# An idle-time run of unit-matrix turns on TensorE, and hops, loads and sums put in another order, in a fused three-stage layer

**Trace summary.** The page is one execution under the profiler, slowest core; times in us unless marked ns, Lnnn a source line. Parts: engine busy times, 40 slices in busy tenths (PEclk is TensorE's granted clock), DMA queues, the critical chain, the costliest instruction groups (busy, mean ns, idle before and its releaser), DMA issues.

```text
span 606.8 us, 8471 instructions
## 1 busy us (share of the span) xinstructions
PE 565.9 (93%) x3270; PEld 492.3 (81%) x3270; DVE 397.7 (66%) x617; ACT 300.9 (50%) x511; POOL 79.0 (13%) x139
## 2 busy tenths in 40 slices
PE   2699998898999998998999979999999999999996
PEld 2699787777888786886974769999999999999995
DVE  6875979999799999635257866455545554555422
ACT  2788327736834843254567874445434543454010
POOL 5881012021002103107100000000000000000000
PEclk9889999999999999998999989999999999999999
DMA  8750123333533317199714798544445334542301
GB/s 314 289 168 2 70 70 104 105 104 105 173 105 116 127 57 212 45 327 325 256 65 125 179 261 198 134 120 117 121 136 167 115 105 133 163 122 70 100 39 70
DMA packets 52661, 85.17 MB, mean 140 GB/s; under 512 B 5147, under 2 KB 38299, under 8 KB 52494
## 3 DMA queue, kind: packets, MB, share of 16 engines
q1 hardware_dynamic: 50414, 80.44, 43.5%
q10 hardware_dynamic: 2208, 4.19, 1.8%
HBM read 42.67 MB, written 31.47 MB: 122 GB/s over the span
## 4 chain that ended last, share of the span: by engine, by line
PE 67%; DVE 23%; issue 4%; DMA 3%; ACT 2%; SPq 1%; DVEq 0%; ACTq 0%
PE acc L1389 16%; PE acc L1391 16%; PE acc L1390 16%; DVE rtmp L1091 3%; PE tp L1389 3%; PE tp L1390 3%; PE tp L1391 3%; DVE d_lo L986 3%; DVE right L1091 2%; PE side L1414 2%; DVE right L1112 2%; DVE left L1115 2%; DVE h_t L1040 2%; DMA m_nat<-in_L_attn_mask_dram 1%; PE tp L1366 1%
## 5 line engine op out<-in xcount | busy, mean ns | idle before, releaser
L1389 PE MATMUL acc<-w_hi,d_hi 128*128 128x512 f32 (+3 forms) x672 | 250.2, 372 | 12.5 <-DVE d_lo L986 8.8
L1391 PE MATMUL acc<-w_hi,d_lo 128*128 128x512 f32 (+3 forms) x672 | 242.9, 361 | 0.0
L1390 PE MATMUL acc<-w_lo,d_hi 128*128 128x512 f32 (+3 forms) x672 | 242.4, 361 | 0.0
L1389 PEld LDWEIGHTS acc<-w_hi,d_hi 128*128 128x128 f32 x672 | 127.7, 190 | 31.9 <-DVE d_lo L986 11.5
L1391 PEld LDWEIGHTS acc<-w_hi,d_lo 128*128 128x128 f32 x672 | 127.6, 190 | 19.0
L1390 PEld LDWEIGHTS acc<-w_lo,d_hi 128*128 128x128 f32 x672 | 127.9, 190 | 9.8
L754 ACT ACTIVATE kst<-side 128x512 f32<-128x512 f32 x32 | 19.1, 597 | 69.1 <-PE side L1414 68.9
L1009 DVE STREAM_TRANSPOSE dT<-q_t 128x1024 f32<-128x1024 f32 x20 | 45.6, 2279 | 5.1 <-DMA q_t<-d_t 4.5
L615 POOL TENSOR_TENSOR ltmp<-c_im,lead 128x1024 f32<-128x1024 f32 x12 | 26.1, 2175 | 171.6 <-DVE left L1115 171.6
L1391 PE MATMUL tp<-w_hi,d_lo 128*128 128x256 f32 x160 | 45.1, 282 | 0.0
L1389 PE MATMUL tp<-w_hi,d_hi 128*128 128x256 f32 x160 | 45.1, 282 | 0.0
(11 more groups left out here) (196 smaller groups left out, 853.0 us busy)
## 6 DMA issues: line engine op xcount, KB each, us to landing
q_t<-d_t SPq DMA_DIRECT2D x80, 128.0 KB, 3.4
out_dram<-h_t SPq DMA_DIRECT2D x19, 512.0 KB, 3.8
taps<-kst SPq DMA_DIRECT2D x16, 512.0 KB, 4.2
h_t<-taps SPq DMA_DIRECT2D x16, 512.0 KB, 3.3
mid_x<-h_t SPq DMA_DIRECT2D x16, 512.0 KB, 5.0
h_t<-mid_x SPq DMA_DIRECT2D x16, 512.0 KB, 4.8
m_nat<-in_L_attn_mask_dram SPq DMA_DIRECT2D x8, 512.0 KB, 7.3
w_nat<-in_L_attn_weight_dram SPq DMA_DIRECT2D x8, 512.0 KB, 5.7
```

Of the source, the lines that this page charges most:

```text
L1389: mm(dst, l_hi, r_hi, start=start, stop=False)
L1390: mm(dst, l_hi, r_lo, start=False, stop=False)
L1391: return mm(dst, l_lo, r_hi, start=False, stop=stop)
```

**Old kernel.**

| what | value |
|---|---|
| median of 3 runs | 610.27 us (609.41 to 613.34) |
| the profiled execution, its own time | 608.87 us |
| span of the profile | 606.8 us, 8471 instructions |
| mean granted TensorE clock | 0.988 |

**Computes.**

```python
def reference(x, txt, tok..., attn_w, attn_mask, gate, ffn_w, bias, lora_A, lora_B, lora_A_shared, lora_B_shared):
    # tok: an S4D kernel of 128 channels, 64 complex modes, 1024 taps, for 16 batches
    h = tok(log_dt, x, B, inv_A_real, A_imag, 1024)            # [16, 128, 1024]
    h = concatenate([h, txt], axis=1)                          # [16, 160, 1024], txt [16, 32, 1024]
    w_masked = attn_w * (mask.reshape(32, 32, 32, 32).sum(axis=(1, 3)) > 0 spread over 32x32 blocks)
    h = h + einsum('bsk,nk->bsn', layernorm(h), w_masked)      # product 1, 1024x1024
    A_eff = einsum('bn,nri->bri', gate, lora_A)                # [16, 32, 1024]
    B_eff = einsum('bn,nor->bor', gate, lora_B)                # [16, 1024, 32]
    n = layernorm(h)
    h = h + n @ ffn_w + bias + up(B_eff, down(A_eff, n)) + up(B_shared, down(A_shared, n))
    return h
```

**Modification.** TensorE turns the unit matrix 28 times into a free bank before it waits for the first mask; three steps of the weight stage change places; the statistics of tiles 0 and 1 on ScalarE are cut into parts. VectorE finishes a block's sums ahead of the next tile's split. lora_A and lora_B are loaded by GpSimd, most of lora_B three blocks earlier, and the four reorderings of lora_A are shared by GpSimd, ScalarE and VectorE. All `up_load`s follow the end of product 1, so that `hop(T1 + 1)` no longer stands behind two of them.

```diff
 # SyncE
             def up_load(s):
-                if s < NTXT - 1:
-                    sp.wait_ge(w1_free, 2 * s + 2)
-                else:
-                    sp.wait_ge(gemm_ok, T1)
+                sp.wait_ge(gemm_ok, T1)
...
-                if g == T1 - 1:
-                    for i in range(2):
-                        sp.wait_ge(up_out[i], 64)
-                    sp.wait_ge(bi_out, 32)
-                    up_load(0)
-                    up_load(1)
                 store_mid(g - 1)
...
             nat2(T1 + 3)
-            up_load(2)
+            for i in range(2):
+                sp.wait_ge(up_out[i], 64)
+            sp.wait_ge(bi_out, 32)
+            up_load(0)
             store_mid(T1 - 1)
             hop(T1 + 2)
             nat2(T1 + 4)
+            up_load(1)
             hop(T1 + 3)
             nat2(T1 + 5)
-            up_load(3)
             hop(T1 + 4)
+            up_load(2)
...
+                if g == T1 + 2:
+                    up_load(3)
 # GpSimd
             for q in range(NQ):
                 if q % QB:
                     other_factors(q)
+                if q == NQ - 3:
+                    pool.wait_ge(wave_ok, NM)
+                    pool.dma_start(bl_nat[:, 0:NLORA - 1, :, :],
+                                   lora_B[0:NLORA - 1].rearrange("n (p c) r -> p n c r", c=OPB)).then_inc(lb_in, 16)
+            pool.wait_ge(r_ok, NQ)
+            pool.wait_ge(l_ok, NQ)
+            pool.dma_start(a_nat[:, :, :], lora_A.rearrange("n (r q) i -> (n r) q i", q=NQR)).then_inc(la_in, 16)
+            pool.dma_start(bl_nat[:, NLORA - 1, :, :], lora_B[NLORA - 1].rearrange("(p c) r -> p c r", c=OPB)).then_inc(lb_in, 16)
...
-            for q in range(NQR):
-                if q == NQR - 1:
-                    pool.wait_ge(aperm_ok, 1)
-                G.tensor_copy(a_perm[q], a_nat[:, q, :].rearrange("p (k j) -> p j k", j=KC)).then_inc(aperm_ok, 1)
-            pool.wait_ge(lb_in, 16)
+            for q in (0, NQR - 1):
+                ins = G.tensor_copy(a_perm[q], a_nat[:, q, :].rearrange("p (k j) -> p j k", j=KC))
+                if q == 0:
+                    then(ins)
+                else:
+                    ins.then_inc(aperm_ok, 1)
+            pool.wait_ge(lb_in, 32)
 # ScalarE: stats(t) is now mean(t), spread(t), root(t)
             center(2)
             hi_weight(1)
+            mean(0)
+            hi_tile1(1)
             center(3)
-            hi_tile1(1)
+            spread(0)
             modes_out(0, 4, 0)
             hi_weight(2)
+            mean(1)
             center(4)
             hi_weight(3)
-            stats(0)
+            spread(1)
...
             center(7)
-            stats(1)
+            root(0)
+            root(1)
...
-                if g == T1 - 5:
-                    low_rank_loads()          # waited for r_ok, l_ok; issued a_nat and all of bl_nat
...
+                if g == T1 - 5:
+                    act.wait_ge(la_in, 16)
+                    S.activation(a_perm[2], a_nat[:, 2, :].rearrange("p (k j) -> p j k", j=KC), ACT.Copy).then_inc(aperm_ok, 1)
 # VectorE
                 elif g == 3:
                     refine(g - 1)
-                    factors(1)
+                    build(1)
+                    raw_turns(TURNS[g])
                     lo_tile1(4)
-                    sums(1)
-                    raw_turns(TURNS[g])
                     turns(TURNS[g])
                     build(2)
...
                     elif len(blocks) == 2:
+                        if blocks[0] % QB == 1:
+                            refine(g - 1)
                         build(blocks[0])
-                        refine(g - 1)
-                        factors(blocks[1])
+                        if blocks[0] % QB != 1:
+                            refine(g - 1)
                         lo_tile1(g + 1)
-                        sums(blocks[1])
+                        build(blocks[1])
                     else:
+                        if blocks[0] % QB == 1:
+                            refine(g - 1)
                         build(blocks[0])
-                        refine(g - 1)
+                        if blocks[0] % QB != 1:
+                            refine(g - 1)
...
+                    dve.wait_ge(la_in, 16)    # g == T1 - 5, behind lo_tile1(g + 1)
+                    V.tensor_copy(a_perm[1], a_nat[:, 1, :].rearrange("p (k j) -> p j k", j=KC)).then_inc(aperm_ok, 1)
 # TensorE
+            for j in range(28):
+                nc.tensor.transpose(side[1][:, 0:P], ident[:, :], ident[:, :])
             block_sums(0)
...
             weight_tile(3)
-            block_sums(6)
             pe.wait_ge(k_ev, 1)
             quarter(1, 0)
+            block_sums(6)
             weight_tile(4)
+            quarter(0, 1)
             block_sums(7)
-            quarter(0, 1)
             weight_tile(5)
...
-                    pe.wait_ge(aperm_ok, NQR)
+                    pe.wait_ge(aperm_ok, NQR - 1)
...
-                    elif g == T1 - 1:
-                        ins.then_inc(w1_free, 1)
...
-                        if k == KC - 1:
+                        if k == (KC - 3 if g == 3 else KC - 1):
                             for q in TAPS.get(g, ())[1:]:
                                 tap_products(q)
```

More of the change, by code:

```diff
@@ L216, in build_fusion_layer @@
         tr_ok, hi_ok, lo_ok = sem("tr_ok"), sem("hi_ok"), sem("lo_ok")
-        w1_free = sem("w1_free")
         gemm_ok, main_ok, acc_free = sem("gemm_ok"), sem("main_ok"), sem("acc_free")
@@ L692, in hi_tile2, with mean @@
                 S.activation(d_hi[t % 2][:, :, :], dT[:, :, :], ACT.Copy).then_inc(hi_ok, 1)
-            def stats(t):
+            def mean(t):
                 f = t % 8
@@ L702, in stats, with spread, root @@
                 then(S.activation(rest[:, :], h_t[BUF[t]][:, :], ACT.Copy, scale=-1.0 / D, accum_out=sc[:, f, 0:1]))
+            def spread(t):
+                f = t % 8
+                rest = d_t[0] if t < T1 + 2 else spare
                 then(S.activation(rest[:, :], h_t[BUF[t]][:, :], ACT.Square, bias=sc[:, f, 0:1], accum_out=sc[:, f, 1:2]))
+            def root(t):
+                f = t % 8
                 S.activation(sc[:, f, 2:3], sc[:, f, 1:2], ACT.Sqrt, bias=half_pi[:, 2:3], scale=1.0 / D)\
                  .then_inc(st_ok[t // T1], 1)
+            def stats(t):
+                mean(t)
+                spread(t)
+                root(t)
             def normal(t):
@@ L790, in _ @@
             waves(0, first=False)
[L792 to L796, removed]
             def shared_hi():
```

**Forecast.** TensorE was taken to bound the kernel, busy 565.9 of 606.8 us, with VectorE as often in the chain between roughly 60 and 260 us. Terms summed to 19 us, taken as 16: 594 us, range 588 to 601.

**Outcome.** Faster: a run takes 3.5% less time than it did.

The changed kernel takes 589.06 us (median of 4 runs, 588.44 to 589.95) against 610.07 us of the kernel before (4 runs, 609.41 to 613.34): 21.0 us less, a ratio of 0.965 with a 95% interval of 0.961 to 0.968. The profiled execution took 588.44 us, its span is 586.3 us.

What follows compares the result with a forecast made beforehand.

Steps and rivals of the forecast that it cites:

- Idle time is what bounds, and the second stage stays: Whole kernel: the change fills waits within TensorE's about 41 us of idle time; the saturated second stage stays as is.
- The weight stage: Weight stage: quarter(1, 0) ahead of the block sum fills a 2.56 us wait and holds the clock, about 2.5 plus 1.5 us.
- The turns: Start of the kernel: 28 turns fit the idle 8 us and let first transposes run at full clock, 0.5 to 1 us.
- The middle: Third tile of taps: VectorE's 3.3 us idle filled, 3 us; splitting tiles earlier cuts TensorE's 8.8 us of waits, 2.5 us.
- VectorE has the same work: Low parts of tiles: VectorE's work stays the same though a tile is split earlier, so only 2.5 us were counted.
- Gating: Gating: the wait for lora_A's copies goes and the products behind it no longer run slow, 2.9 plus 1.5 us.
- The transition: Passage to the second stage: the hop behind two up loads held the last weight splits and TensorE; 3.7 plus 1 us.
- the strongest way to the other side: VectorE and ScalarE block on lora_A's load, up loads collide with hops, warm-up delays the first block sum: 613 us.
- The sum of 19 us less 3 us for overlap: Whole kernel: terms sum to 19 us; gains overlap and some become new waits, so 16 us were taken.

**Why the prediction came out as it did, point by point.**

The main cause of the measured outcome is VectorE's new order between tiles 2 and 15 of the first stage: alone it took 9.9 of the 21.0 us off (599.94 us against 609.80; interval 7.0 to 12.1). The rest is the weight stage's order (4.2 us alone), the hops ahead of the up loads (3.9) and the loads of lora_A and lora_B (1.9). The four come to 19.8 us, and all of them together, without the turns of the unit matrix, to 21.0 (589.51 against 610.55).

**Idle time is what bounds, and the second stage stays.** Forecast from TensorE's 41 us of idle time. It held in the main: TensorE's busy time went from 565.9 to 566.1 us, the 28 turns among it, while the span fell by 20.5. Without the turns it is busy for 562.7 of 589.7 us, so of the 17.1 us that the span of that trace is shorter, 13.9 are idle time and 3.2 busy time; products that no longer run at the slow clock are part of the latter.

**The weight stage, 4 us by the quarter moved ahead of the block sum.** It held. With the weight stage's order alone the kernel took 4.2 us less, and the quarters' products kept the full clock (0.28 us each, where the kernel before has 0.42 us at a granted clock of 0.79 and 0.87). ScalarE's order, which the forecast left out, belongs to it: the low part of tile 1 was begun at 23.04 us instead of 25.14, as its split no longer stood behind a weight's centring. The two orders were not tried apart.

**The turns, 0.5 to 1 us, as the first transposes would run at the full clock.** This step failed. The first eight transposes of the first weight take 1.97 us with the turns as without, since TensorE waits 0.88 and then 2.15 us between the turns and them, and the granted clock of 15 to 20 us is 0.50:

```profile
2.84 5.77 PE L1457 MATMUL side<-ident 128*128 128x128 f32 x28 [2.84 <-POOL ident L516]
9.63 0.41 PE L1378 MATMUL acc<-msum,blocks 128*128 128x32 f32 x2 [0.88 <-DVE msum L991]
12.19 1.97 PE L1392 MATMUL tp<-ident,w_nat 128*128 128x128 f32 x8 [2.15 <-ACT w_nat L670]
...
17.47 1.94 PE L1392 MATMUL tp<-ident,w_nat 128*128 128x128 f32 x8 [1.35 <-DVE w_lo L1005]
```

Later, in the same kernel, eight transposes take 1.04 us. The transposes of the second weight, at 17.47 us, take 1.94 or 1.07 us whether the turns are there or not (1.07 in the kernel before, 1.94 in the changed kernel without turns, both values in two executions with them). With and without the turns the changed kernel takes 589.59 and 589.51 us. Put into the kernel before alone, they did take 3.2 and 3.3 us off, each time with a wait for lora_A 250 us later of 1.1 and 1.0 us instead of 2.9. The loads by GpSimd shorten that same wait, which would be why the two don't add; the link between the turns and the load is not shown.

**The middle, 3 us for VectorE's wait at the third tile of taps and 2.5 us for the tiles split earlier.** The mechanism was right but not whole, and nearly half of the size was missing: 5.5 us forecast, 9.9 measured alone. The term left out is contention with GpSimd. In the kernel before GpSimd's product began 0.2 us after a two-operand instruction of VectorE in four places, and VectorE lost each time: three products took 2.98 us instead of 1.22, VectorE's three small products of the S4D tables (its raw turns) 3.11 instead of 1.36, 7.0 us in all. The forecast said "VectorE has the same work"; its busy time fell by 5.0 us (7.0 saved, less 1.2 for the copy of lora_A that it took over and 0.85 for one product that GpSimd still slows). Moving the add of the finished tile ahead of the products in three steps, with nothing else changed, took 3.5 us off (606.32 against 609.80), which is most of the 4.4 us missing. The raw turns' 1.75 us, the filled wait of 3.3 us and the earlier splits were not tried one by one, so how the other 6.4 us divide among them is not known. The rows were there to be read before: one line of the program, one shape, sixteen products with a median of 1.22 us and a longest of 2.98.

**Gating, 2.9 us of wait and 1.5 us of clock.** The wait went to 0.93 us, as the shared factors now come last, and the clock held; in the trace 3.5 us. With only the loads and copies of lora_A and lora_B moved the kernel took 1.9 us less, within 0.9 and 3.7, so the term of 4.4 us was too large, by the new wait of 0.9 us at least. That the clock holds is not certain either: in the trace of the changed kernel without the turns the wait is 1.53 us, the granted clock falls to 0.57 behind it, and the stretch takes 21.5 us instead of 19.3.

**The transition, 3.7 us of wait and 1 us of clock.** It held: the wait is 0.4 us, and with the hops put ahead of the up loads alone the kernel took 3.9 us less. The collision of up loads and hops, part of the strongest way to the other side, is real but small in the changed kernel, where 0.6 us of the lead is given back in the second stage. With the hops alone one trace, of an unusually slow execution, has a new wait of TensorE of 1.5 us. VectorE and ScalarE held nothing up by waiting for lora_A.

**The sum of 19 us less 3 us for overlap.** The deduction failed. The stretches follow one another and each has its own last wait: 4.2, 9.3, 3.5 and 4.2 us in the two timelines, 0.6 us given back. Measured alone the parts come to 19.8 us and together to 21.0; a loss of 3 us by overlap would want parts of 24 us. The 594 us forecast lie 5 us above the 589.06 measured. Too small were the middle by 4.4 us and the weight stage's order by 0.2, and 3 us of deduction and 1.2 by which the whole exceeds the sum of its parts come on top; too large were gating by 2.5 us, the transition by 0.8 and the turns by the 0.5 that the sum gave them. So it is in part luck that 589.06 us lie inside 588 to 601, and only 1 us inside: 3.8 us of terms too large hid part of 8.8 us the other way.

**What to carry to other kernels.**

Where a stage is bound by VectorE, look at the spread of one instruction's duration, not at its mean: here a product of 2.98 us among others of 1.22 was one that ran beside GpSimd's, and the time was had back by order alone, with an instruction that reads PSUM or a short one put where GpSimd starts. Gains in stretches that follow one another, each with its own last wait, added here within the noise (19.8 and 21.0 us); a deduction for overlap wants a wait that both would fill. A lead read from two single traces is good to a microsecond or two: in kernels with the same first 50 us of program the same transposes began at 54.3 to 57.0 us. Work that is meant to keep TensorE's clock up has to reach up to the work that it is for: here quarters moved into the gap did it, turns with gaps of 0.88 and 2.15 us behind them did not.

**What was not expected of the hardware.**

Which of the two engines loses is not fixed. In the changed kernel VectorE's raw turns and GpSimd's product begin 0.23 us apart, as they did in the kernel before, yet now VectorE takes 1.36 us and GpSimd 4.08 instead of 2.00 (GpSimd's row, first of the kernel before, then of the changed one):

```profile
91.50 2.00 POOL L615 TENSOR_TENSOR ltmp<-c_im,lead 128x1024 f32<-128x1024 f32 x1 [11.13 <-DVE left L1115]
```

```profile
82.00 4.08 POOL L610 TENSOR_TENSOR ltmp<-c_im,lead 128x1024 f32<-128x1024 f32 x1 [5.79 <-DVE left L1134]
```

On GpSimd those 2.1 us cost nothing: it then idles 8.7 us until its next product. The durations fit one engine standing still until the other is done, rather than both running slowly. In the kernel before a GpSimd product ends at 130.39 us and the slowed VectorE product, begun at 128.49, ends 1.08 us behind it; in the changed kernel GpSimd's product ends at 86.08 us, 1.96 us being its usual length, and VectorE's last instruction with two operands in SBUF ends at 84.26. What decides the loser was not tried.

The granted clock reads 1.00 from the start, also while nothing has run yet; the durations tell otherwise. The 28 turns take 5.77 us, 0.21 us each, while eight transposes at the full clock take 1.04 us; in two of the four traces with turns they take 4.84 and 4.86 us, as the last dozen come 0.11 us apart instead of 0.21. This agrees with the Trainium skill, "TensorE: Matmul & The Clock Gate", Part 1, What's actually happening: the throttled state is the default, and activity lifts it.

With the turns alone in the kernel before, its time fell by 3.2 and 3.3 us in two sessions, and lora_A, loaded 250 us later, landed in 10.2 us in both traces, against 11.1 to 12.4 us in five kernels without them. The effect is steady and unexplained.
